# Rows of 16 KB instead of 8 KB for most of a covariance-attention kernel's transfers

**Profile.** How to read it: one execution, slowest core, us unless ns; L and a number is a source line. 1 busy time by engine, 2 the same in 40 slices (tenths; PEclk the granted TensorE clock), 3 DMA queues, 4 the chain that set the end, 5 groups by cost and what they waited for, 6 DMA issues and landing times.

```text
span 1288.0 us, 17448 instructions
## 1 busy us (share of the span) xinstructions
PE 1048.5 (81%) x7392; PEld 358.4 (28%) x7392; DVE 575.9 (45%) x605; ACT 332.1 (26%) x456; POOL 450.2 (35%) x381
## 2 busy tenths in 40 slices
PE   5898978879688796877969779698796977969775
PEld 1332323323222232222323223222232222322221
DVE  1363635526264362543626436254362643626434
ACT  1232322213122231222313223122131322313233
POOL 0152533415244151442514415144151442514337
PEclk9999999979999898999989989889898988989988
DMA  9999999999999999999999999999999999999969
GB/s 392 421 417 425 426 426 427 426 427 425 426 426 426 426 426 426 426 426 416 423 426 424 427 403 426 426 409 426 416 422 425 421 425 416 415 426 420 425 283 392
DMA packets 73997, 538.14 MB, mean 418 GB/s; under 512 B 8224, under 2 KB 8384, under 8 KB 8384
## 3 DMA queue, kind: packets, MB, share of 16 engines
q1 hardware_dynamic: 39168, 285.23, 53.1%
q0 software_dynamic: 34560, 251.67, 46.5%
q10 hardware_dynamic: 192, 0.13, 0.0%
HBM read 268.57 MB, written 268.44 MB: 417 GB/s over the span
## 4 chain that ended last, share of the span: by engine, by line
DMA 49%; PE 35%; DVE 7%; ACT 3%; POOL 3%; issue 2%; SPq 1%; DVEq 0%; POOLq 0%
DMA out_dram<-ring 34%; DMA ring<-in_x_dram 15%; PE ps_out L272 14%; PE ps_y L253 11%; PE ps_t L236 5%; DVE ring L416 5%; PE ps_s L243 4%; POOL ring L202 3%; ACT shift L352 1%; PE ps_s L285 1%; SPq L172 1%; DVE tT L408 1%; ACT t_sb L335 1%; PE ps_s L279 1%; ACT t_sb L364 1%
## 5 line engine op out<-in xcount | busy, mean ns | idle before, releaser
L416 DVE SCALAR_TENSOR_TENSOR ring<-ps_out,weights_sb,ring 128x1024 f32<-128x1024 f32 x378 | 471.0, 1273 | 198.4 <-PE ps_out L272 197.2
L272 PE MATMUL ps_out<-y_sb,v_sb 32*128 32x512 f32 x2048 | 360.3, 649 | 49.1 <-DVE ring L416 38.5
L236 PE MATMUL ps_t<-ring,weights_sb 128*32 128x512 f32 x2048 | 270.4, 634 | 119.1 <-DMA ring<-in_x_dram 111.3
L208 POOL DMA_DIRECT2D out_dram<-ring x240 | 132.9, 554 | 628.8 <-DVE ring L416 566.4
L202 POOL TENSOR_TENSOR ring<-ring,shift 128x1024 f32<-128x1024 f32 x120 | 282.7, 2355 | 167.6 <-ACT shift L352 167.6
L408 DVE STREAM_TRANSPOSE tT<-t_sb 128x512 f32<-128x512 f32 x128 | 91.2, 713 | 456.6 <-ACT t_sb L335 430.3
L253 PE MATMUL ps_y<-ring,weights_sb 128*32 128x512 f32 x2048 | 284.1, 668 | 0.0
L352 ACT ACTIVATE shift<-ps_out,weights_sb 128x1024 f32<-128x1024 f32 x120 | 133.8, 1115 | 527.9 <-PE ps_out L272 527.9
L243 PE MATMUL ps_s<-tT 128*128 128x129 f32 x1024 | 155.1, 296 | 41.8 <-DVE tT L408 41.6
L272 PEld LDWEIGHTS ps_out<-y_sb,v_sb 32*128 32x128 f32 x2048 | 107.3, 186 | 248.7 <-issue 104.7
L243 PEld LDWEIGHTS ps_s<-tT 128*128 128x128 f32 x1024 | 130.3, 199 | 164.1 <-DVE tT L408 107.3
(11 more groups left out here) (25 smaller groups left out, 51.0 us busy)
## 6 DMA issues: line engine op xcount, KB each, us to landing
ring<-in_x_dram SPq DMA_DIRECT2D x256, 1024.0 KB, 11.3
out_dram<-ring POOLq DMA_DIRECT2D x240, 1024.0 KB, 32.3
out_dram<-ring SPq DMA_DIRECT2D x16, 1024.0 KB, 5.1
weights_sb<-in_weights_dram ACTq DMA_DIRECT2D x1, 98.0 KB, 5.2
w_sb<-in_w_wT_dram ACTq DMA_DIRECT2D x1, 32.0 KB, 5.7
```

The lines of the kernel that those rows point to most:

```text
L208: pool.dma_start(out_blocks[image, :, k, bass.ts(n, TILE)], ring[:, s]).then_inc(stored[s], 16)
L236: mm = pe.matmul(ps_t[q * IC:(q + 1) * IC, :], theta_sb[:, k, :], chunk(image, n, k, q), start=(k == 0), stop=(k == KB - 1))
L272: mm = pe.matmul(ps_out[:, half, c, :], v_sb[rows, bass.ts(k, P)], y_sb[rows, n % 2, :], start=True, stop=True)
L416: dve.scalar_tensor_tensor(out=x_of, in0=ps_out[:, half, :, :], scalar=w_bias[:, k:k + 1], in1=x_of, op0=ALU.add, op1=ALU.add).then_inc(ou ...
```

**Starting point.**

| quantity | before |
|---|---|
| time, median of three runs | 1293.44 us |
| profiled execution: time, span | 1289.75 us, 1288.0 us |
| DMA moved | 538.14 MB, mean 418 GB/s |
| TensorE matmuls busy | 1048.5 us (81%) |
| VectorE, ScalarE, GpSimd busy | 45%, 26%, 35% |
| load of 1 MB, issue to landing (median) | 11.3 us (256 of them) |
| store of 1 MB by GpSimd, issue to landing | 32.3 us (240 of them) |
| store of 1 MB by SyncE (last image) | 5.1 us (16 of them) |

**Task.**

```python
xf = x.reshape(b, c, m)                                    # 16 x 256 x 16384
g_x = einsum('ic,bcm->bim', g_w, xf) + g_b[None, :, None]
t = einsum('ic,bcm->bim', theta_w, xf) + theta_b[None, :, None]
mu = mean(t, axis=-1)
sigma = einsum('bim,bjm->bij', t, t) / m - mu[:, :, None] * mu[:, None, :]
attn = softmax(sigma / sqrt(ic), axis=-1)                  # 32 x 32 per image
y = einsum('bij,bjm->bim', attn, g_x)
w_y = einsum('ci,bim->bcm', w_w, y) + w_b[None, :, None]
out = (w_y + xf).reshape(b, c, h, w)
```

**Patch.** The ring keeps its size but has 12 slots of two tiles. A pair of tiles of one channel block is loaded by one transfer of 2 MB in rows of 16 KB, and stored by one. Two sets of transfers stay at 1 MB: the loads of the last two tiles of each image, and the stores of the first two tiles (of all tiles in the last image). A load of two tiles waits for the stores of both. The order in which blocks are expanded follows the pairs (both tiles' k = 0, then both tiles' k = 1), and TensorE, ScalarE, VectorE and GpSimd are reordered to it. VectorE takes the second half of the odd tiles, where it took that of k = 0. theta of an image's tile 6 moves behind the projections of tile 0.

```diff
-    UNITS = TILES * KB
-    SLOTS = 24
+    WIDE = 2 * TILE
+    UNITS = TILES // 2 * KB
+    SLOTS = 12
...
+    def single_load(image, n):
+        return n >= TILES - 2
+
+    def single_store(image, n):
+        return image == LAST_IMAGE or n < 2
+
+
+
+    def expands(image):
+        if image == LAST_IMAGE:
+            return [(image, n, k) for n in range(TILES) for k in range(KB)]
+        return [(image, n + i, k) for n in range(0, TILES, 2) for k in range(KB) for i in range(2)]
+
+    ORDER = [step for image in range(IMAGES) for step in expands(image)]
+    PLACE = {step: i for i, step in enumerate(ORDER)}
...
-            return k == 0
+            return n % 2 == 1
...
     def units(image, n, k):
-        return tiles(image, n) * KB + k
+        return tiles(image, n) // 2 * KB + k
 
     def slot(image, n, k):
         return units(image, n, k) % SLOTS
 
 
-    def marks(image, n, k):
-        return 16 * (units(image, n, k) // SLOTS + 1)
-
-
     def unit(u):
-        return u // UNITS, u % UNITS // KB, u % KB
+        return u // UNITS, u % UNITS // KB * 2, u % KB
+
+
+
+    WHOLE = 2
+
+    def counted(single):
+        marks, table = {}, {}
+        for u in range(IMAGES * UNITS):
+            image, n, k = unit(u)
+            for i in range(2):
+                part = i if single(image, n) else WHOLE
+                key = part, u % SLOTS
+                if part != WHOLE or i == 0:
+                    marks[key] = marks.get(key, 0) + 16
+                table[image, n + i, k] = *key, marks[key]
+        return table
+
+    LOADED, STORED = counted(single_load), counted(single_store)
...
-        ring = sb("ring", [P, SLOTS, TILE])
+        ring = sb("ring", [P, SLOTS, WIDE])
...
+        def tile_of(image, n, k):
+            return ring[:, slot(image, n, k), bass.ts(n % 2, TILE)]
+
+        def wide_of(image, n, k):
+            return ring[:, slot(image, n, k)]
...
             def load(u):
                 image, n, k = unit(u)
-                s = slot(image, n, k)
-                sp.dma_start(ring[:, s], x_blocks[image, :, k, bass.ts(n, TILE)]).then_inc(x_loaded[s], 16)
+                if single_load(image, n):
+                    for i in range(2):
+                        part, s, _ = LOADED[image, n + i, k]
+                        sp.dma_start(tile_of(image, n + i, k), x_blocks[image, :, k, bass.ts(n + i, TILE)])\
+                            .then_inc(x_loaded[part, s], 16)
+                else:
+                    part, s, _ = LOADED[image, n, k]
+                    sp.dma_start(wide_of(image, n, k), x_blocks[image, :, k, bass.ts(n // 2, WIDE)])\
+                        .then_inc(x_loaded[part, s], 16)
...
-                sp.wait_ge(stored[slot(image, n, k)], marks(image, n, k))
+                for i in range(2 if single_store(image, n) else 1):
+                    part, s, marks = STORED[image, n + i, k]
+                    sp.wait_ge(stored[part, s], marks)
                 load(u + SLOTS)
...
             def store(image, n, k):
-                s = slot(image, n, k)
-                pool.wait_ge(out_added, MADE[image, n, k, 0])
-                pool.wait_ge(out_added if by_vector(image, n, k, 1) else shift_added, MADE[image, n, k, 1])
-                pool.dma_start(out_blocks[image, :, k, bass.ts(n, TILE)], ring[:, s]).then_inc(stored[s], 16)
+
+                if single_store(image, n):
+                    for i in range(2):
+                        part, s, _ = STORED[image, n + i, k]
+                        made(image, n + i, k)
+                        pool.dma_start(out_blocks[image, :, k, bass.ts(n + i, TILE)], tile_of(image, n + i, k))\
+                            .then_inc(stored[part, s], 16)
+                else:
+                    part, s, _ = STORED[image, n, k]
+                    for i in range(2):
+                        made(image, n + i, k)
+                    pool.dma_start(out_blocks[image, :, k, bass.ts(n // 2, WIDE)], wide_of(image, n, k))\
+                        .then_inc(stored[part, s], 16)
...
-            for image in range(IMAGES):
-                for n in range(TILES):
+            for image in range(LAST_IMAGE):
+                for n in range(0, TILES, 2):
                     for k in range(KB):
-                        if not by_vector(image, n, k, 1):
-                            add_shift(image, n, k)
-                        if image < LAST_IMAGE:
-                            store(image, n, k)
+                        add_shift(image, n, k)
+                        store(image, n, k)
...
-                    pe.wait_ge(x_loaded[slot(image, n, k)], marks(image, n, k))
+                    part, s, marks = LOADED[image, n, k]
+                    pe.wait_ge(x_loaded[part, s], marks)
...
-            def last_tile(image):
-
+            def last_tiles(image):
+
+                moments_of(image, LAST - 2)
                 for k in range(KB):
                     project(image, 0, k)
+                theta(image, LAST - 1)
+                project(image, 1, 0)
+                theta(image, LAST)
                 moments_of(image, LAST - 1)
-                theta(image, LAST)
-                project(image, 1, 0)
                 moments_of(image, LAST)
                 attention(image)
 
             def both_phases(image):
-                for n in range(TILES):
-                    expand(image, n, 0)
-                    if n + 2 < TILES:
+                for a in range(0, TILES, 2):
+                    b, c, d = a + 1, a + 2, a + 3
+                    expand(image, a, 0)
+                    expand(image, b, 0)
+                    if a > LAG:
+                        moments_of(image + 1, b - LAG - 2)
+                    if c < TILES:
                         for k in range(KB):
-                            project(image, n + 2, k)
-                    if n > LAG:
-                        moments_of(image + 1, n - LAG - 1)
-                    expand(image, n, 1)
-                    if n >= LAG:
-                        theta(image + 1, n - LAG)
-                for n in range(TILES - LAG, LAST):
-                    moments_of(image + 1, n - 1)
-                    theta(image + 1, n)
-                last_tile(image + 1)
+                            project(image, c, k)
+                    expand(image, a, 1)
+                    expand(image, b, 1)
+                    if a >= LAG:
+                        theta(image + 1, a - LAG)
+                    if d < TILES:
+                        for k in range(KB):
+                            project(image, d, k)
+                    if a >= LAG:
+                        theta(image + 1, b - LAG)
+                        moments_of(image + 1, a - LAG)
+                last_tiles(image + 1)
...
-                for n in range(TILES):
-                    add_out(image, n)
-                    if n >= LAG:
-                        turn_t(image + 1, n - LAG)
+                for a in range(0, TILES, 2):
+                    for k in range(KB):
+                        for n in (a, a + 1):
+                            add_out(image, n, k)
+                    if a >= LAG:
+                        for n in (a, a + 1):
+                            turn_t(image + 1, n - LAG)
```

More of the change, by code:

```diff
@@ L34, in covariance_attention_kernel @@
     LAST_IMAGE = IMAGES - 1
-    assert KB == 2 and HALVES == 2
+    assert KB == 2 and HALVES == 2 and LAG == 2
+    def single_load(image, n):
[8 more added lines that the diff above has]
+    PLACE = {step: i for i, step in enumerate(ORDER)}
     def by_vector(image, n, k, half):
@@ L49, in covariance_attention_kernel @@
     dve_made = act_made = FREE
-    for image in range(IMAGES):
-        for n in range(TILES):
[L52 to L58, removed]
+    for image, n, k in ORDER:
+        for half in range(HALVES):
+            if by_vector(image, n, k, half):
+                dve_made += 1
+            else:
+                act_made += 1
+            MADE[image, n, k, half] = dve_made if by_vector(image, n, k, half) else act_made
     def tiles(image, n):
@@ L126, in covariance_attention_kernel @@
         ps_v = ps_s[:, 256:256 + C]
-        x_loaded = [sem(f"x_loaded{s}") for s in range(SLOTS)]
-        stored = [sem(f"stored{s}") for s in range(SLOTS)]
-        last_stored = [sem(f"last_stored{u}") for u in range(UNITS)]
+        x_loaded = {key: sem(f"x_loaded{key[0]}_{key[1]}") for key in sorted({(p, s) for p, s, _ in LOADED.values()})}
+        stored = {key: sem(f"stored{key[0]}_{key[1]}")
+                  for key in sorted({STORED[step][:2] for step in ORDER if step[0] < LAST_IMAGE})}
+        last_stored = [sem(f"last_stored{u}") for u in range(TILES * KB)]
         weights_loaded = sem("weights_loaded")
@@ L153, in covariance_attention_kernel @@
         DVE_STEPS = 4
+        def tile_of(image, n, k):
+            return ring[:, slot(image, n, k), bass.ts(n % 2, TILE)]
+        def wide_of(image, n, k):
+            return ring[:, slot(image, n, k)]
```

(106 more changed lines are left out.)

**Forecast.** The prediction took the kernel as bound by its DMA transfers: 1293.4 us less 11 for fewer packets, plus 5 for image boundaries and the end, gave about 1287 us, between 1270 and 1304.

**After the run.** Run time went up by 1.8%.

The changed kernel takes 1315.99 us (median of four, 1311.42 to 1323.09) against 1294.41 us: a ratio of the runs of 1.0184, 95% interval 1.0140 to 1.0228 (the two medians alone give 1.0167). It is slower; the profiled execution has a span of 1311.8 us against 1288.0.

What follows compares the result with a forecast made beforehand.

Steps and rivals of the forecast that it cites:

- A higher rate from longer rows: In the transfers: fewer packets, so 431 instead of 426 GB/s, 1.2% on 73% of the bytes, some 11 us less.
- The image boundary: Between images: one more MB from store to last load, about 2.5 us, mostly hidden; 3 us lost in all.
- The strongest opposite case: At nearly all 15 boundaries the later last load empties the engines: 37 us against 11, about 1319 us; slower had chance 0.31.
- The end: At the kernel's end, while the last attention is made, a later last load adds directly: up to 2.5 us.

Runs made afterwards that it cites:

- wide loads alone: Against the kernel before, compute order kept: loads of the first six tiles are 2 MB and wait for both stores, all stores 1 MB; 1314.48 us, ratio 1.0180.

**Why the prediction was wrong.**

**The verdict.** Forecast was 1287 us, in a range of 1270 to 1304, with faster as the likelier side; measured was 1316, slower by 1.84%. The main cause, with rather more than half of the loss by the measured ratios, is that the change gives the two DMA queues rows of different length at the moment when the last loads of an image count. The engines move as many packets from one queue as from the other (498 and 493 in 25 us), so the loads in rows of 8 KB had 3.69 MB beside 7.03 MB of stores in rows of 16 KB: a third instead of half. Making the last two tiles' loads 2 MB as well, in rows of 16 KB, and nothing else, brought the changed kernel from 1.84% to 0.83% over the kernel before (1302.3 us); making the stores of tiles 4 to 7 1 MB in rows of 8 KB brought it to 1.30% (1306.0 us). In both, the last load of an image came sooner after its issue: 16.7 and 17.9 us in the median, against 26.9 us in the changed kernel and 11.2 us before. What is left with equal rows, 0.83%, is about what the new order of compute costs alone (0.72%).

**A higher rate from longer rows: right in kind, never collected.** The forecast took 1.2% on 73% of the bytes, 11 us. Its 431 GB/s came from one stretch of 5 us in rows of 8 KB, so it priced no longer row. Full slices of a fortieth of the span do reach 428 to 431 GB/s instead of 425 to 427, some 0.9%. But the mean over the span fell from 418 to 410 GB/s. The forecast also took the engines as idle for a part of the last two slices; before, the busy share falls in one of them only.

**The image boundary: the step that failed.** The forecast counted one more MB on the path from store to load to theta, "about 2.5 us at the full rate", mostly hidden, 3 us in all. The runs show two more MB, at a third of the rate. From issue to landing of the last load at one boundary, the load queue moved 2.36 MB in the kernel before (11.14 us) and 4.30 MB in the changed one (26.98 us). With the transfers changed and the order of compute left as it was, that load took 28.50 us, and the kernel 1321.3 us. With the same waits and every 2 MB transfer cut into two of 1 MB in rows of 8 KB it was 4.37 MB and 19.79 us, and the kernel took 1300.7 us. So the added MB cost some 9 us of that path and the uneven split as much again. The store ahead became faster, 17.24 us instead of 32.46 with the transfers alone, and that makes up for most of it: store and load together took 45.7 us instead of 43.6. These 2.1 us were not hidden by the next image's loads, as the forecast had it: with the transfers alone each image took 2.0 us more (80.9 instead of 78.9), and 14 images 27.4 us, not 3. In the changed kernel the 14 images took 17.0 us more. With all loads in rows of 16 KB, where TensorE waited for loads for 7.8 us in all, 10.3 of these stayed.

On this, the Trainium skill, DMA: Bandwidth & Descriptors, section "Queues, rings and completion order", says that each DMA engine goes round the queues that have work for it, packet by packet. The trace agrees in the counts of its own packets, which are single rows: 289 of the stores (4.21 MB) beside 292 of the loads (2.13 MB) in 15 us of the run with the transfers alone. While an image's last load was under way, the median share of the loads in these packets lay between 0.48 and 0.52 in all ten kernels, whatever the rows' length.

**The strongest opposite case.** The forecast's slower branch, engines that run dry behind nearly every boundary, named 1319 us at worst. Its time was near, but its mechanism was not the one that the runs show. Behind a boundary the load queue was nearly empty (0.23 MB of 4.01 MB in 10 us), yet the engines stayed busy with stores (a share of 1.02 at 401 GB/s), and their busy share fell below 0.9 in only 4 of 226 stretches of 5 us. That its time came near is in part luck: its 37 us were set against a gain of 11 us that was not had, and it has no loss from the order of compute. The coupling in pairs by itself cost only 0.66% (1300.7 us).

**The order of compute: left out of the sum.** The forecast has no term for the reordering of TensorE, ScalarE and VectorE, and gives no reason. With it alone, and all transfers at 1 MB, the kernel took 1302.4 us, +0.72%. Both expansions of a pair stand back to back and wait for PSUM: TensorE's idle time behind VectorE rises from 38.5 to 149.8 us, and that behind loads falls from 111.3 to 19.0 us. The first two images, 68.7 and 77.6 us before, took 78.3 and 78.5, level with the 78.9 us that an image takes on average before. That late loads or a low clock find no reserve then fits this. With all loads in rows of 16 KB, nine of 14 images took 78.9 us, with a mean granted clock of 0.933, and five 80.9 to 81.2 us, with 0.90: those five add some 11 us, as much as the 14 images lost to the kernel before. Interleaving the projections between the expansions in the changed kernel brought nothing (1315.8 us): TensorE's wait on VectorE fell from 149.3 to 65.1 us, and that on loads rose from 17.1 to 65.5.

**The start: no term in the forecast.** The first store goes out at 64.2 us instead of 57.8, 6.4 of the 23.8 us that the span is longer. Order alone gives 61.6, transfers alone 61.2; what delays it was not separated. The end, for which up to 2.5 us were forecast, cost 0.4 us.

**What stays open.** The parts do not add up: transfers alone +2.29%, order alone +0.72%, both +1.84%. That the slower compute hides a part of the late loads fits the waits (17.1 us for loads with both, 135.5 with the transfers alone), but no run isolates it. In the profiled execution, the changed kernel is only 8.6 us longer than that with all loads wide, while the medians are 13.7 us apart. Of these, 4.0 us are also between the kernel before measured beside the one and beside the other (1294.4 and 1290.4 us); the rest can't be assigned to lines. By the profiled spans alone the unequal rows are 8.6 of 23.8 us, by the ratios 1.01 of 1.84 points. Why wide loads alone (1314.5 us) cost 1.80% stays open: one stretch showed 1.35 MB of stores beside 2.38 MB of loads, but while its last loads were under way the bytes were even. That stretches with one queue alone, at some 405 GB/s for stores, make up the lost rate is argued from the changed kernel's trace and was not tested apart.

**What to carry to other kernels.**

When two DMA queues are full at once, row length is a weight: whoever lengthens the rows of one queue takes bytes from the other. Compare packets and bytes by queue in the stretch before the transfer that everybody waits for, and give that transfer rows at least as long as those of whatever flows beside it. A mean rate that is already at its top does not make a kernel insensitive to order: check how much reserve the compute cycle has (here 68.7 us in the first image against 79 in the mean) before it is rearranged.

**What the hardware showed that was not expected.**

- With both queues full, bytes follow the length of rows, not the number or size of transfers: with 1 MB loads in rows of 8 KB beside 2 MB stores in rows of 16 KB, 3.55 against 7.09 MB in 25 us, from exactly 481 packets each.
- Rows of 16 KB are worth some 0.9% of the rate in full slices (428 to 431 against 425 to 427 GB/s), less than an uneven split costs.
- A busy share near 1 is not one rate. With almost all bytes from the stores, the changed kernel moved 401 GB/s at a share of 1.02 (710 to 720 us), and 428 GB/s at 1.01 with both queues full (740 to 750 us).
- The granted clock makes an image's time jump. With all loads wide, two boundaries without a wait for loads took 28.5 and 26.2 us from the last store to the next first one; in the longer one two thetas of 16 matmuls ran at half clock. Its timeline, and then its windows (clock before the DMA share):

```profile
751.04 3.64 PE L303 MATMUL ps_t<-ring,weights_sb 128*32 128x512 f32 x16
755.49 3.64 PE L303 MATMUL ps_t<-ring,weights_sb 128*32 128x512 f32 x16 [0.81 <-ACT t_sb L410]
...
766.90 1.92 PE L303 MATMUL ps_t<-ring,weights_sb 128*32 128x512 f32 x16
```

```profile
740.00:750.00 10.00, 8.00 (x44) 3.29 (x44) 6.40 (x6) 2.52 (x3) 3.69 (x3) 0.97 1.01 428
750.00:760.00 10.00, 9.19 (x42) 2.13 (x39) 2.63 (x3) 1.38 (x2) 2.15 (x2) 0.52 1.00 429
```

The clock was 0.52 in the mean from 750 to 760 us, nearly all of it at the lower of its two levels (1.2 of 2.4 GHz). In the 10 us before, TensorE was busy for 8.00 us at a clock of 0.97.
